# Transposing half of the first attention-output tile on TensorE instead of by DMA, in a macaron transformer layer

## The edit

For tile 0 of phase B2 alone, both quads of heads 8 to 15 are transposed by TensorE, as eight 128x128 matmuls with the identity into banks 5 and 6, at head 6 of step 1, just ahead of the first projection. ScalarE copies bank 5, VectorE bank 6, into `oT[0]`. The two DMA transposes of that tile are no longer issued, and the waits on their semaphores are replaced or counted one less. All other tiles go as before.

```diff
--- before.py
+++ after.py
@@ -111,7 +111,7 @@
     "t_p0", "t_p1", "t_p2", "t_p3", "t_p4", "t_r0", "t_r1", "t_r2",
     "o_t0", "o_t1", "o_t2",
 
-    "p_mm5", "p_mm6", "p_ev5", "p_ev6",
+    "p_mm5", "p_mm6", "p_ev5", "p_ev6", "ot_mm", "ot_eva", "ot_evd",
 
     "ln_st", "ln_ag", "ln_var", "ln_as", "ln_rstd", "ln_nm", "ln_ap", "x3_ap", "x3_mm", "x3_ev", "x3_apd", "x3_evd",
 
@@ -482,9 +482,14 @@
         e.wait_ge(sem, 16 * (k + 1))
 
 
-def o_left(e, K, quad):
-
-    e.wait_ge(K.o_t[quad % 3], 16 * (quad // 3 + 1))
+def o_left(e, K, R, quad):
+
+    first = 2 * R.NQ
+    if quad in (first, first + 1):
+        e.wait_ge(K.S.ot_mm, quad - first + 1)
+    else:
+        skipped = any(quad > q and quad % 3 == q % 3 for q in (first, first + 1))
+        e.wait_ge(K.o_t[quad % 3], 16 * (quad // 3 + 1 - skipped))
 
 
 
@@ -832,10 +837,15 @@
             e.wait_ge(S.y_add, 4 * R.NT + g - 8)
     if c0 == 0 and qd == 0:
         e.wait_ge(K.ld_os[i % 2], 16 * (i // 2 + 1))
-        o_left(e, K, quad)
+        if i == 0:
+            e.wait_ge(S.ot_eva, 1)
+        else:
+            o_left(e, K, R, quad)
     for c in range(c0, c1):
-        if c == 12 and qd == 0:
-            o_left(e, K, quad + 1)
+        if c == 12 and g == 0:
+            e.wait_ge(S.ot_evd, 1)
+        elif c == 12 and qd == 0:
+            o_left(e, K, R, quad + 1)
         m = e.matmul(K.bank(5 + g % 2), K.oT[i % 2][:, c * 128:(c + 1) * 128],
                      K.w(K.w1, qd, c), start=(c == 0), stop=False)
     if c1 == NCH:
@@ -843,6 +853,20 @@
             e.wait_ge(K.ld_c[i % 2], 16 * (i // 2 + 1))
         e.matmul(K.bank(5 + g % 2), K.cu[i % 2], K.bs_sb[:, qd * 512:(qd + 1) * 512],
                  start=False, stop=True).then_inc(S.o_mm, 1)
+
+
+def pe_ot(e, K, R):
+
+    S = K.S
+    p_evicted(e, K, R, len(tp_slots(R)))
+    for x in range(2):
+        quad = 2 * R.NQ + x
+        e.wait_ge(S.av_ev, quad + 1)
+        for j in range(4):
+            m = e.matmul(K.bank(5 + x, j * 128, j * 128 + 128),
+                         K.o_sb[quad % 3][:, j * 128:(j + 1) * 128], K.id_sb[:],
+                         start=True, stop=True)
+        m.then_inc(S.ot_mm, 1)
 
 
 def pe_x3(e, K, R, j, x, n):
@@ -925,6 +949,8 @@
                 pe_gate_b(e, K, R, i - 3, n)
             if h < 6 and o2:
                 pe_o(e, K, R, i - 2, 1 + h // 2, c1, c2)
+            if h == 6 and i == 1:
+                pe_ot(e, K, R)
             if h == 6 and o1:
                 pe_o(e, K, R, i - 1, 0, 0, 4)
             if h == 6 and f3:
@@ -1242,6 +1268,12 @@
     dve_bn(e, K, 2 * R.NT + i, xu, qd)
 
 
+def dve_ot(e, K):
+    S = K.S
+    e.wait_ge(S.ot_mm, 2)
+    e.tensor_copy(K.oT[0][:, 1536:2048], K.bank(6)).then_inc(S.ot_evd, 1)
+
+
 def dve_ln3(e, K, R, j):
 
     S = K.S
@@ -1284,6 +1316,8 @@
             if att:
                 dve_max(e, K, R, a, h)
             dve_p(e, K, R, 8 * a + h - 2)
+            if h == 6 and i == 1:
+                dve_ot(e, K)
             if h % 2 == 0 and o2:
                 dve_o(e, K, R, i - 2, h // 2)
             if h == 6 and o2:
@@ -1540,7 +1574,7 @@
     e.wait_ge(S.av_mm, 2 * quad + 2)
     e.wait_ge(S.a_rcp, quad + 1)
     if quad >= 3:
-        o_left(e, K, quad - 3)
+        o_left(e, K, R, quad - 3)
     else:
         e.wait_ge(K.st_k[quad], 16 * count(4 * R.NT, quad, 3))
     for j in range(4):
@@ -1568,6 +1602,12 @@
                 act_av(e, K, R, 2 * a)
 
 
+def act_ot(e, K):
+    S = K.S
+    e.wait_ge(S.ot_mm, 1)
+    e.activation(K.oT[0][:, 1024:1536], K.bank(5), AF.Copy).then_inc(S.ot_eva, 1)
+
+
 def act_nm3(e, K, R, j):
 
     S = K.S
@@ -1609,6 +1649,8 @@
         f3 = 0 <= i - 3 < R.NQ
         for h in range(8):
             n = 8 * a + h
+            if h == 6 and i == 1:
+                act_ot(e, K)
             if f3 and (h == 0 or h == 1 and i - 3 < R.NQ - 1):
                 act_x3(e, K, R, i - 3, h, n)
             if h == 2 and f3:
@@ -2187,8 +2229,9 @@
                 sp_o1(e, K, 2 * R.NQ - 1)
             if h == 0 and o1:
                 sp_cu(e, K, R, i - 1)
+            if h == 0 and o1 and i > 1:
                 sp_o(e, K, R, i - 1, 0)
-            if h == 3 and o1:
+            if h == 3 and o1 and i > 1:
                 sp_o(e, K, R, i - 1, 1)
             if h in (0, 2) and o2:
                 sp_u(e, K, R, i - 2, h // 2 + 2)
...
```

More of the change, by code:

```diff
@@ L1817, in pool_st_q, with pool_st_o @@
                 in_=K.q2T[qd - 2]).then_inc(K.st_q[qd - 2], 16)
-def pool_st_o(e, K, quad):
-    o_left(e, K, quad)
+def pool_st_o(e, K, R, quad):
+    o_left(e, K, R, quad)
     i, j = divmod(quad, 2)
@@ L1882, in pool_phase_b1 @@
             if h == 0 and a >= 2:
-                pool_st_o(e, K, 2 * a - 3)
+                pool_st_o(e, K, R, 2 * a - 3)
             if h == 1 and a == R.NQ - 1:
@@ L1895, in pool_phase_b1 @@
             if h == 5 and a >= 1:
-                pool_st_o(e, K, 2 * a - 2)
+                pool_st_o(e, K, R, 2 * a - 2)
             if a == R.NQ - 2 and h == 7:
@@ L1932, in pool_phase_b2 @@
             if h == 0 and i == 0:
-                pool_st_o(e, K, 2 * R.NQ - 3)
+                pool_st_o(e, K, R, 2 * R.NQ - 3)
             if h == 5 and i == 1:
-                pool_st_o(e, K, 2 * R.NQ - 1)
+                pool_st_o(e, K, R, 2 * R.NQ - 1)
             if h == 1 and i + 1 < R.NQ:
@@ L1944, in pool_phase_b2 @@
             if h == 5 and i == 0:
-                pool_st_o(e, K, 2 * R.NQ - 2)
+                pool_st_o(e, K, R, 2 * R.NQ - 2)
             if i == 0 and h < 7:
```

## The program it belongs to

```python
def _L0_attn_ref(hidden_states, wq, wk, wv, wo):   # 16 heads of 128, window 1024, rotary
    q = split_heads(hidden_states @ wq); k = split_heads(hidden_states @ wk)
    v = split_heads(hidden_states @ wv)
    ...
    q = _apply_rotary(q, cos, sin); k = _apply_rotary(k, cos, sin)
    valid = (k_pos > q_pos - WINDOW) & (k_pos <= q_pos)
    attn = jnp.einsum('bhqd,bhkd->bhqk', q, k) * scale
    attn = jax.nn.softmax(jnp.where(valid, attn, neg), axis=-1)
    out = jnp.einsum('bhqk,bhkd->bhqd', attn, v)
    out = out.transpose(0, 2, 1, 3).reshape(Bsz, Ln, NUM_HEADS * HEAD_DIM)
    return out @ wo

def _L0_ffn_ref(x, gate_w, lora_A, lora_B):          # 8 experts of rank 16, the top 2 of them
    ...
    h = jnp.einsum('td,erd->ter', xf, lora_A)
    out = jnp.einsum('ter,te,eor->to', h, combine, lora_B) * SCALING

x = L0_attn_hidden_states                            # [4, 4096, 2048] float32
x = x + 0.5 * _L0_ffn_ref(_layernorm(x), gate_w, lora_A, lora_B)
x = x + _L0_attn_ref(_layernorm(x), wq, wk, wv, wo)
x = x + 0.5 * _L0_ffn_ref(_layernorm(x), gate_w, lora_A, lora_B)
```

## The kernel as it stood

| what | value |
|---|---|
| time, median of 3 runs | 1564.59 us |
| profiled execution, time | 1558.19 us |
| profiled execution, span of its slowest core (core 2) | 1556.6 us |
| spans of all cores | 1523.2 to 1556.6 us |
| TensorE busy in matmuls | 1402.9 us (90%) |
| VectorE, ScalarE, GpSimd busy | 940.2 us (60%), 705.9 us (45%), 400.1 us (26%) |
| share of the last chain: TensorE, DMA, issue | 67%, 10%, 7% |
| copy of a 128x512 bank by ScalarE (L1357), mean | 596 ns |
| TensorE busy, 1047 to 1054 us, core 2 | 5.00 us, granted clock 0.50 |
| TensorE busy, 1054 to 1063 us, core 2 | 0.00 us, DMA share 1.11 |
| TensorE busy, 1063 to 1075 us, core 2 | 11.98 us, granted clock 0.86 |

### One profiled run, no edit

How to read it: one execution, slowest core, us unless ns; L and a number is a source line. 1 busy time by engine, 2 the same in 40 slices (tenths; PEclk the granted TensorE clock), 3 DMA queues, 4 the chain that set the end, 5 groups by cost and what they waited for, 6 DMA issues and landing times.

```text
span 1556.6 us, 37957 instructions; the slowest of 8 cores (1523.2 to 1556.6 us)
## 1 busy us (share of the span) xinstructions
PE 1402.9 (90%) x12372; PEld 876.1 (56%) x12372; DVE 940.2 (60%) x1870; ACT 705.9 (45%) x1448; POOL 400.1 (26%) x797
## 2 busy tenths in 40 slices
PE   2679698999999999999999999967999999999994
PEld 1334343444444444699998999843555555555552
DVE  5563333546646642256678888853567777777753
ACT  3564311212222113345566566663565655656541
POOL 0011202221222212111114445460111233433321
PEclk8689899999999999999999999987999999999996
DMA  9999936789999758758999999997899999999852
GB/s 266 310 262 221 191 90 157 154 180 168 191 148 198 179 151 289 249 119 165 177 180 189 173 190 177 178 252 178 174 192 208 208 196 198 203 199 206 179 147 84
DMA packets 454583, 294.76 MB, mean 189 GB/s; under 512 B 381904, under 2 KB 394448, under 8 KB 452080
## 3 DMA queue, kind: packets, MB, share of 16 engines
q1 hardware_dynamic: 400336, 160.84, 55.5%
q0 software_dynamic: 41376, 106.23, 26.2%
q10 hardware_dynamic: 12672, 25.17, 5.6%
HBM read 156.52 MB, written 65.60 MB: 143 GB/s over the span
## 4 chain that ended last, share of the span: by engine, by line
PE 67%; DMA 10%; issue 7%; ACT 6%; DVE 5%; SPq 3%; POOL 1%; ACTq 0%; DVEq 0%; POOLq 0%
PE ps_all L571 27%; PE ps_all L676 14%; PE ps_all L839 8%; PE ps_all L766 5%; PE ps_all L730 5%; DMA work<-work 5%; SPq L1962 2%; ACT work L1600 2%; DMA work<-xu 2%; PE ps_all L508 2%; DVE stat L950 1%; ACT work L1516 1%; PE ps_all L873 1%; DMA w<-wv 1%; DMA y<-work 1%
## 5 line engine op out<-in xcount | busy, mean ns | idle before, releaser
L571 PE MATMUL ps_all<-w,work 128*128 128x512 bf16 x2304 | 523.2, 386 | 5.6 <-ACT w L1389 1.9
L571 PEld LDWEIGHTS ps_all<-w,work 128*128 128x128 bf16 x2304 | 226.9, 99 | 285.0 <-issue 27.5
L1184 DVE TENSOR_REDUCE nm<-ps_all 128x1 f32<-128x1024 f32 (+7 forms) x288 | 292.6, 1017 | 123.9 <-PE ps_all L741 106.2
L1516 ACT ACTIVATE work<-ps_all,nm 128x1024 bf16<-128x1024 f32 (+7 forms) x226 | 216.8, 959 | 184.9 <-DVE nm L1184 168.8
L839 PE MATMUL ps_all<-w,work 128*128 128x512 bf16 x1152 | 280.1, 380 | 15.3 <-DMA work<-work 10.0
L676 PE MATMUL ps_all<-work,w 128*128 128x128 bf16 x4608 | 279.3, 219 | 1.3 <-ACT work L1357 1.3
L676 PEld LDWEIGHTS ps_all<-work,w 128*128 128x128 bf16 x4608 | 262.9, 98 | 9.3 <-issue 1.7
L839 PEld LDWEIGHTS ps_all<-w,work 128*128 128x128 bf16 x1152 | 105.7, 98 | 122.3 <-issue 22.8
L730 PE MATMUL ps_all<-w,work 128*128 128x512 bf16 (+3 forms) x520 | 139.1, 345 | 15.7 <-ACT work L1600 13.8
L950 DVE BATCH_NORM_STATS2 stat<-xu 128x6 f32<-128x512 f32 x192 | 128.6, 689 | 32.7 <-DMA xu<-x_ext 18.4
L1809 POOL TENSOR_TENSOR work<-work,mwt_sb 128x128 bf16<-128x128 bf16 x160 | 69.6, 435 | 285.6 <-DMA work<-work 229.8
(11 more groups left out here) (107 smaller groups left out, 1527.8 us busy)
## 6 DMA issues: line engine op xcount, KB each, us to landing
tab<-x_ext SPq DMA_DIRECT2D x72, 256.0 KB, 4.5
y<-work POOLq DMA_DIRECT2D x72, 256.0 KB, 4.1
xu<-x_ext SPq DMA_DIRECT2D x15, 1024.0 KB, 7.9
xu<-wq SPq DMA_DIRECT2D x13, 1024.0 KB, 7.8
w<-wk ACTq DMA_DIRECT2D x12, 1024.0 KB, 11.7
w<-wv ACTq DMA_DIRECT2D x12, 1024.0 KB, 8.5
unT_s<-work POOLq DMA_DIRECT2D x18, 512.0 KB, 5.4
kT_s<-work POOLq DMA_DIRECT2D x72, 128.0 KB, 2.7
```

The costliest lines, as they stand in the source:

```text
L571: i = e.matmul(K.bank(kv_bank(r)), K.unT[t % G][:, c * 128:(c + 1) * 128], K.w(w, qd, c), start=(c == 0), stop=(c == NCH - 1))
L1184: e.reduce_max(K.nm[:, n % 4:n % 4 + 1], reg[:, 0:128 * len(kv)], axis=AX, negate=True).then_inc(S.a_max, 1)
L1516: e.activation(p[:, 0:w], K.ps[:, (n % 2) * 1024:(n % 2) * 1024 + w], AF.Exp, bias=K.nm[:, n % 4:n % 4 + 1], accum_out=K.sums[:, n % 16:n ...
```

## A guess before measuring

It took the slowest core as the bound: the 9.15 us wait less added work starts the projection some 7 us earlier; less 1 or 2 leaves 5 to 7. Some 5.5 off 1564.6 gives 1559 us, range 1553 to 1566.

## On the chip

Faster: a run takes 0.56% less time than it did.

The changed kernel takes 1555.45 us (median of 20 runs, 1549.8 to 1565.58), the kernel before 1566.33 us (median of 20). The ratio to before, of the means, is 0.9944, 95% interval 0.9919 to 0.9968: 0.56% less time, 8.8 us of 1566.3, between 5.0 and 12.7 us by the interval. The ratio leaves out two slow runs of the kernel before (1609.73 and 1661.45 us); the medians, which lie 10.9 us apart, do not. The profiled execution took 1549.8 us; its slowest core was core 0, at 1547.9 us.

A forecast was written before the change was run, and what follows sets the result against it.

The forecast's parts named there:

- the transpose was late because of other traffic: Core 2, ahead of the first output projection: the DMA transpose landed 15.9 us after issue, behind a backlog; TensorE waited 9.15 us.
- the landing hangs on other traffic and not on the issue: Core 2: transposes issued at 1047.0 and between 1051.8 and 1053.3 all landed near 1063 us, so a backlog sets the landing.
- The cost of TensorE's path: Ahead of the first projection: transposes 1.2 us, ScalarE's copy 0.6, hand-overs about 1; projection some 7 us earlier, near 1056.
- 1 or 2 us would come back: After the projection's start, TensorE would lose at most 1 or 2 us waiting for a probability block, leaving 5 to 7.
- the rival named in the forecast: Backlog still delays probability blocks and loads, TensorE waits for those, the new work only adds: 1567 us; no separate chance given.
- The cap by the odd cores: Slowest-core metric: odd core 7, at 1548.4 us against core 2's 1556.6, gains about nothing and caps the gain at about 8.
- its main mechanism: On even cores, the change takes TensorE's 9.15 us wait for a DMA transpose off the path to the first output projection.
- its two costs: Added work on TensorE's path (1.2 us transposes, 0.6 copy, about 1 hand-overs), and at most 1 or 2 us lost again later.

## Looking back

### Why the prediction was right

**The main cause.** The gain is one wait. In the kernel before, TensorE on each even core stood still for 7.3 to 12.3 us (mean 9.6 over eight cores, four in each of two profiles) ahead of the first output projection, until a DMA transpose had landed that was issued some 7 us before TensorE ran out of work. In the changed kernel the same gap, with the eight transposes in it, is 1.4 to 1.8 us (mean 1.6). The difference is 8.0 us, and from the projection to the second expert block both kernels take 26.3 us on average, so the mean gain was kept. The whole kernel got 8.8 us faster (5.0 to 12.7).

**That the transpose was late because of other traffic** was forecast from its 15.9 us to landing. It was shown: in a kernel with seven of the output weight's loads cut to a quarter of their bytes, and every transpose of this output tile still by DMA, the first one landed in 4.1 to 6.1 us, in place of 13.9 to 18.7 us, and TensorE waited 0.04 to 0.44 us. The Trainium skill, in "DMA: Bandwidth & Descriptors", section "Queues, rings and completion order", says that each DMA engine goes round-robin between the queue rows it has work for, a packet at a time. These runs fit that a transpose from SyncE's queue shares the engines with GpSimd's loads; they do not show the order of the packets.

**That the landing hangs on other traffic and not on the issue** was the forecast's reading of landings near 1063 us for transposes issued some 6 us apart. It left out that the transposes are part of each other's traffic. With the first moved to TensorE and the second left to the DMA and issued at the same point, the second landed 6.2 to 7.8 us after the last score matmul, not 8.1 to 13.2. TensorE's stretch from that matmul to the second expert block was then 28.8 us on average, against 27.9 for the whole change and 35.8 before. Most of the gain comes from the first.

**The cost of TensorE's path** was put too high. The forecast summed 1.2 us of transposes, 0.6 us of copy and about 1 us of hand-overs, and had the projection begin some 7 us earlier. The gap shrank by 8.0 us: ScalarE's copy ran beside the second four transposes, so that TensorE waited only 0.41 us for it (0.79 us on the cores where the profile names an exponential on ScalarE as what it waited for), and the sum was 1.4 to 1.8 us. The Trainium skill's "VectorE: DVE Perf Modes", section "The three transpose paths", gives 390 ns for one 128x128 transpose on TensorE and 1309 ns by DMA; here eight back to back took 1.01 us, 0.13 us each, at a granted clock of 0.50, the 1.2 GHz level, so 390 ns is not what each one costs in a row of them. A 128x512 transpose by DMA took 2.3 us at the least and 13.9 to 18.7 us here, set by the traffic around it.

**That 1 or 2 us would come back** was wrong as a net: 26.3 us from the projection to the second expert block, before and after. That the net is nothing is in part luck. TensorE's waits in that part did grow, from 0.4 to 1.0 us on average, and a higher granted clock at its start (0.83 against 0.67 over the first 6 us) made up for it; the forecast had no term for the clock, and why it came back sooner was not found. The forecast had used the first probability block's landing of before, 10.5 us after the last score matmul on average. In the changed kernel the block landed after 6.5 us. With the two transposes issued again for no use, beside the new path, it landed after 9.2 us, and the stretch from the last score matmul to the second expert block was 2.9 us longer. So the rival named in the forecast, that TensorE would wait for blocks and loads instead, is seen: it struck one of eight cores of the changed kernel (2.0 us for a query load and 2.3 us for a transpose, a stretch of 32.5 us) and four of eight with the unused transposes. But how much of it the two transposes cause is not settled. The 2.9 us have a standard error of 1.5 us, and four of these five cores are also among those on which GpSimd issued its last weight loads late, for a reason ahead of the change. Why two small transposes should hold back what follows by some 3 us was not found.

**The cap by the odd cores** was read from one execution, in which the longest odd core took 1548.4 us. It never bound: in the 20 runs of the changed kernel the slowest core was an even one each time, with a median of 1553.6 us, and the slowest odd core's median was 1540.7 us. One execution's odd core was taken for a fixed floor. The odd cores pay for the change without gaining: on core 5 the projection followed the preceding matmuls with no idle time before, and in the changed kernel it begins about 1.4 us after them; this does not show in the metric.

The forecast of 1559 us, a gain of 5.5, was thus right in its sign and its main mechanism, and short in size by its two costs: hand-overs that overlap, and a give-back that did not come as a net.

### What to carry to other kernels

When an engine waits for a small transfer whose time to landing is many times that of the same transfer elsewhere in the trace (here 15.9 us against a median of 4.5), the price is the traffic around it, and moving the work to an engine that is itself waiting costs only what that engine adds: here 1.6 us for two 128x512 transposes. Allow for the traffic that is taken away too: the next transfer can then land sooner than the old trace shows, here after 6.5 us in place of 10.5. For a change whose size is below the spread of single executions, compare one stretch of the same engine over all cores that have the wait, and look at what differs between cores ahead of the stretch (here, when the last large loads were issued) before a difference is put down to the change. Where two stretches come out equal, compare their waits and their granted clocks as well; here two differences cancelled.

### What the runs showed of the hardware

- A DMA transpose of 128x512 took 13.9 to 18.7 us from issue to landing among 512 KB weight loads and 4.1 to 6.1 us with those loads cut to a quarter.
- With two such transposes issued that nobody reads, the next one landed 2.6 us later on average, and four of eight cores had a stretch of 33.5 to 34.4 us, against one of eight, at 32.5 us, without them; the rest had 26.2 to 29.1 us. The difference of the means, 2.9 us, is two standard errors.
- With one of two such transposes taken away, the other, issued at the same point, landed 6.2 to 7.8 us after TensorE's last matmul, in place of 8.1 to 13.2 us.
- The granted clock was 0.50 (1.2 GHz) while TensorE was busy for 5.0 of 7 us ahead of the wait, and stayed there through the 9 us of idling. Over the first 6 us of the projection it was 0.62 to 0.74 after that idling. Without it, it was 0.67 to 0.93 in the changed kernel, but 0.51 to 0.68 in the kernel with only the first quad on TensorE.
